# Narrow group inputs and a new order of the weight banks in the experts of a transformer block

**Profiler page.** How to read it: one execution, slowest core, us unless ns; L and a number is a source line. 1 busy time by engine, 2 the same in 40 slices (tenths; PEclk the granted TensorE clock), 3 DMA queues, 4 the chain that set the end, 5 groups by cost and what they waited for, 6 DMA issues and landing times. The chain is left out here.

```text
span 886.4 us, 14122 instructions
## 1 busy us (share of the span) xinstructions
PE 710.2 (80%) x5129; PEld 539.8 (61%) x5129; DVE 519.7 (59%) x934; ACT 363.3 (41%) x678; POOL 308.5 (35%) x246
## 2 busy tenths in 40 slices
PE   2757848998789987799969997566969649999997
PEld 2446726775457764577735553356844538888886
DVE  3863676685537764477746750418583366666664
ACT  1341433565435653456635554105451123334330
POOL 2010883685546774356754555003010200000000
PEclk9976957998899997899979999768989669999999
DMA  9621053221352311632118510212650122433300
GB/s 309 234 72 43 18 113 95 60 59 36 102 158 65 71 37 54 187 76 58 42 27 241 152 28 1 40 47 71 205 157 1 15 72 89 130 103 98 98 1 24
DMA packets 47292, 77.32 MB, mean 87 GB/s; under 512 B 15024, under 2 KB 27328, under 8 KB 47008
## 3 DMA queue, kind: packets, MB, share of 16 engines
q1 hardware_dynamic: 45328, 73.78, 29.7%
q10 hardware_dynamic: 1904, 2.74, 0.9%
HBM read 39.80 MB, written 5.24 MB: 51 GB/s over the span
## 5 line engine op out<-in xcount | busy, mean ns | idle before, releaser
L705 POOL TENSOR_TENSOR probs_pair_sum<-probs 128x512 f32<-128x512 f32 x128 | 169.0, 1335 | 170.5 <-PE ps_o L988 165.5
L830 DVE TENSOR_REDUCE row_max<-ps_m 128x1 f32<-128x512 f32 (+1 forms) x256 | 168.4, 682 | 80.3 <-PE ps_m L949 79.1
L759 ACT ACTIVATE probs<-ps_e 128x512 f32<-128x512 f32 x256 | 148.2, 597 | 142.8 <-PE ps_e L965 140.0
L949 PE MATMUL ps_m<-k_stack,q_group 96*128 96x512 f32 (+1 forms) x256 | 117.0, 470 | 13.5 <-DVE row_max L830 8.9
L965 PE MATMUL ps_e<-q_group,k_stack 99*128 99x256 f32 x512 | 114.6, 308 | 13.6 <-DVE q_group L844 9.6
L965 PEld LDWEIGHTS ps_e<-q_group,k_stack 99*128 99x128 f32 x512 | 93.7, 200 | 44.0 <-issue 14.0
L681 POOL TENSOR_TENSOR k_rstd<-k_var,minus_half 128x16 f32<-128x16 f32 x32 | 93.9, 2933 | 2.5
L978 PE MATMUL ps_o<-probs,v 128*32 128x256 f32 x1024 | 82.0, 410 | 0.0
L949 PEld LDWEIGHTS ps_m<-k_stack,q_group 96*128 96x128 f32 x256 | 51.0, 205 | 46.0 <-DVE row_max L830 21.2
L925 PE MATMUL ps_kv<-w_group,ctx_T_hi 128*128 128x256 f32 x232 | 45.3, 300 | 11.5 <-DMA b_group<-b_scratch 8.9
L988 PE MATMUL ps_o<-probs_pair_sum,ones_hd 128*32 128x256 f32 x512 | 52.7, 395 | 0.8 <-POOL probs_pair_sum L705 0.8
(11 more groups left out here) (348 smaller groups left out, 1390.4 us busy)
## 6 DMA issues: line engine op xcount, KB each, us to landing
k_stack<-k_T_hi SPq DMA_DIRECT2D x128, 128.0 KB, 2.4
k_stack<-k_T_lo SPq DMA_DIRECT2D x64, 128.0 KB, 2.5
v<-v_new SPq DMA_DIRECT2D x12, 512.0 KB, 4.5
down_rows<-L_ffn_down_proj_w SPq DMA_DIRECT2D x8, 704.0 KB, 7.3
w_in_rows<-L_attn_W_in SPq DMA_DIRECT2D x18, 256.0 KB, 2.7
ctx_in<-ctx SPq DMA_DIRECT2D x8, 512.0 KB, 12.4
gate_rows<-L_ffn_gate_proj_w SPq DMA_DIRECT2D x8, 512.0 KB, 3.8
up_rows<-L_ffn_up_proj_w SPq DMA_DIRECT2D x8, 512.0 KB, 5.0
```

The source lines that it names most:

```text
L705: pool.tensor_tensor(prs[:, pair % 2, :], probs(n * UN + 2 * j), probs(n * UN + 2 * j + 1), ALU.add).then_inc(s["pair_ready"], 1)
L759: act.activation(probs(i), ps_e[u % 2][:], ACT.Exp).then_inc(s["p_ready"], 1)
L830: dve.reduce_max(mx[:, t, kb:kb + 1], ps_m[u % 2][:, 0:keys_in(kb)], AX.X).then_inc(s["mx_ready"], 1)
L949: pe.matmul(ps_m[u % 2][:, 0:m], qg[0:3 * HD, h, t * P:(t + 1) * P], kst[h % 2][0:3 * HD, kb * BK:kb * BK + m], start=True, stop=True).the ...
```

**Timings so far.**

| what | before |
|---|---|
| median of 3 runs (lowest to highest) | 886.54 us (886.12 to 886.61) |
| profiled execution, its own time | 888.15 us |
| its span in the trace | 886.4 us |
| TensorE matmul busy | 710.2 us (80%) |
| TensorE weight loads busy | 539.8 us (61%) |
| VectorE busy | 519.7 us (59%) |
| ScalarE busy | 363.3 us (41%) |
| GpSimd busy | 308.5 us (35%) |
| granted TensorE clock, mean | 0.899 |

**Computes.**

```python
scores = softmax(x @ gate_w.T, axis=-1)
topk_w, topk_idx = top_k(scores, 8)
w_e = zeros((N, 64)).at[arange(N)[:, None], topk_idx].add(topk_w)
flat = w_e[:, inv_map]                       # N x 8 groups x 8
scalar = flat.sum(-1)
soft = softmax(where(flat == 0, -1e9, flat), axis=-1)
xg = x[:, None, :] + einsum('ngi,ghi->ngh', soft, mask_up_w)
g = einsum('ngh,gih->ngi', xg, gate_proj_w)
u = einsum('ngh,gih->ngi', xg, up_proj_w)
d = einsum('ngi,ghi->ngh', silu(g) * u, down_proj_w)
y = einsum('ng,ngh->nh', scalar, d)
```

**Patch.** The group input becomes an fp32r matmul. Both of its operands are stacks of three pieces of eight rows each (softmax: high, low, high; mask weights: high, high, low), brought to 96 rows (zero rows in the softmax), transposed and copied out of PSUM in `route`: 32 transposes of 96 columns for the weights near its start and 16 for the softmax near its end. The masking and its eight VectorE products go. The mask weights are loaded during the mixer.

In `experts` only the eight gate and up banks are made a turn ahead; the three down banks of a group are made in its own turn. TensorE takes one bank between any two rounds of gate and up products, and the last banks between the pieces of the down products. VectorE's order is written out anew, and ScalarE makes the high part of the group input. The loops over pairs of groups are written out as straight code.

```diff
@@ route @@
         def _(pool):
             link = p.chain(pool, "r_pool_chain")
+            pool.memset(two_part(mst[:, MC * FG:, :, :]), 0.0).then_inc(s["zero_ready"], 1)
+            pool.memset(two_part(sst[:, :, 3:, :]), 0.0).then_inc(s["zero_ready"], 1)
...
         def _(act):
-            first = high_parts(act, keep, 0, 0)
+            first = high_parts(act, keep, 0, 0, 0, 2 * MC)
             act.wait_ge(s["gwT_ps"], 1)
             act.activation(gwT[:], ps_g[0][:, 0:MC * E].rearrange("p (c e) -> p c e", c=MC), ACT.Copy).then_inc(s["gwT_ready"], 1)
-            act.wait_ge(s["muT_ps"], 1)
-            act.activation(keep.muT[0:E, :], ps_g[3][0:E, :], ACT.Copy).then_inc(keep.muT_ready, 1)
+            act.wait_ge(keep.mu_in, 16 * MC)
+            for part in range(2):
+                act.activation(mst[:, 0:MC * FG, part, :], mu[:].rearrange("p c g i -> p (c g) i"), ACT.Copy).then_inc(s["muh_ready"], 1)
+            for g in range(FG):
+                act.wait_ge(s["muT_ps"], g + 1)
+                act.activation(keep.muT[:, g, :], ps_g[2 + g % 2][0:SK, :], ACT.Copy).then_inc(keep.muT_ready, 1)
...
-            steps(first, NT)
+            act.wait_ge(s["softh_ready"], 1)
+            act.activation(sst[:, :, 2, :], two_part(sst[:, :, 0, :]), ACT.Copy).then_inc(s["softl_ready"], 1)
+            for n in (0, 2):
+                act.wait_ge(s["softT_ps"], n + 1)
+                act.activation(keep.softz[:, 2 * n:2 * n + 2, :], ps_s[n][0:SK, :].rearrange("p (g l) -> p g l", g=2), ACT.Copy).then_inc(keep.softz_ready, 1)
...
         def _(dve):
...
             dve.tensor_scalar(hr[:], aggr[:, :, 1], 1e-5, None, ALU.add).then_inc(s["var_h"], 1)
+            dve.wait_ge(s["muh_ready"], 1)
+            dve.tensor_tensor(mst[:, 0:MC * FG, 2, :], mu[:].rearrange("p c g i -> p (c g) i"), two_part(mst[:, 0:MC * FG, 0, :]), ALU.subtract).then_inc(s["mul_ready"], 1)
             dve.wait_ge(s["rstd_h"], 1)
...
-            dve.tensor_tensor(soft[:], soft[:], bc(gsum[:], 2, GS), ALU.mult).then_inc(s["soft_ready"], 1)
-
-            dve.wait_ge(s["softT_ps"], 1)
-            dve.wait_ge(s["masks"], 1)
-            dve.tensor_copy(softT[:], ps_g[0][0:E, LQ:]).then_inc(s["softT_ready"], 1)
-            dve.wait_ge(s["softT_ready"], 1)
-            for g in range(FG):
-                dve.tensor_scalar(keep.softz[0:E, g * LQ:(g + 1) * LQ], softT[:], gmask[:, g:g + 1], None, ALU.mult).then_inc(keep.softz_ready, 1)
-            steps(first, NT)
-            dve.wait_ge(s["zero_ready"], 1)
+            dve.tensor_tensor(sst[:, :, 0, :], soft[:], bc(gsum[:], 2, GS), ALU.mult).then_inc(s["softh_ready"], 1)
+            link(dve.tensor_tensor(soft[:], soft[:], bc(gsum[:], 2, GS), ALU.mult))
+            dve.wait_ge(s["softh_ready"], 1)
+            dve.tensor_tensor(sst[:, :, 1, :], soft[:], two_part(sst[:, :, 0, :]), ALU.subtract).then_inc(s["softl_ready"], 1)
+            for n in (1, 3):
+                dve.wait_ge(s["softT_ps"], n + 1)
+                dve.tensor_copy(keep.softz[:, 2 * n:2 * n + 2, :], ps_s[n][0:SK, :].rearrange("p (g l) -> p g l", g=2)).then_inc(keep.softz_ready, 1)
...
         def _(pe):
...
-            for c in range(MC):
-                last = pe.transpose(ps_g[3][0:E, c * P:(c + 1) * P], mu[:, c].rearrange("p g i -> p (g i)"), keep.ident[:])
-            last.then_inc(s["muT_ps"], 1)
-            first = turn_weights(pe, keep, 0, 0, 0)
+            pe.wait_ge(s["zero_ready"], 2)
+            pe.wait_ge(s["muh_ready"], 2)
+            pe.wait_ge(s["mul_ready"], 1)
+            for g in range(FG):
+                if g >= 2:
+                    pe.wait_ge(keep.muT_ready, g - 1)
+                for c in range(MC):
+                    at = (c * FG + g) * 3 * GS
+                    last = pe.transpose(ps_g[2 + g % 2][0:SK, c * P:(c + 1) * P], two_part(mst_all[:, at:at + SK]), keep.ident[:])
+                last.then_inc(s["muT_ps"], 1)
+            first = turn_weights(pe, keep, 0, 0, 0, 0, 2 * MC)
...
-            steps(first, NT)
+            pe.wait_ge(s["softl_ready"], 2)
+            for n in range(4):
+                for g in (2 * n, 2 * n + 1):
+                    for t in range(QT):
+                        col, at = (g - 2 * n) * LQ + t * P, (t * FG + g) * SK
+                        last = pe.transpose(ps_s[n][0:SK, col:col + P], two_part(sst_all[:, at:at + SK]), keep.ident[:])
+                last.then_inc(s["softT_ps"], 1)
...
@@ experts: ScalarE @@
+            inputs_high(0)
+            down = high_parts(act, keep, 0, 0, 2 * MC, NT)
+            for g in range(FG):
+                ahead = high_parts(act, keep, g + 1, 1 - g % 2, 0, 2 * MC) if g + 1 < FG else iter(())
+                steps(down, 1)
+                silu(g, 0)
+                steps(down, 2)
+                silu(g, 1)
+                steps(ahead, 2)
+                silu(g, 2)
+                steps(ahead, 3)
+                if g + 1 < FG:
+                    inputs_high(g + 1)
+                steps(ahead, 3)
+                down = high_parts(act, keep, g + 1, 1 - g % 2, 2 * MC, NT)
...
@@ experts: VectorE @@
+            dve.wait_ge(keep.scal_ready, 1)
+            inputs(0)
+            inputs_low(0)
+            down = low_parts(dve, keep, 0, 0, 2 * MC, NT)
+            for g in range(FG):
+                more = g + 1 < FG
+                ahead = low_parts(dve, keep, g + 1, 1 - g % 2, 0, 2 * MC) if more else iter(())
+                steps(down, 1)
+                gated(g, 0)
+                steps(down, 2)
+                gated(g, 1)
+                steps(ahead, 2)
+                gated(g, 2)
+                steps(ahead, 2)
                 if more:
                     inputs(g + 1)
...
+                    steps(ahead, 1)
+                    inputs_low(g + 1)
+                steps(ahead, 1)
+                add_output(g, 0)
+                steps(ahead, 1)
+                add_output(g, 1)
+                steps(ahead, 1)
+                down = low_parts(dve, keep, g + 1, 1 - g % 2, 2 * MC, NT)
...
@@ experts: TensorE @@
+            def output(g, t, inner, last_inner):
+                j = g % 2
+                for i in inner:
+                    pe.wait_ge(s["al_ready"], g * FT + i + 1)
+                    for n, (a, b) in enumerate(((ah, dh[j]), (al, dh[j]), (ah, dl[j]))):
+                        last = pe.matmul(ps_y[t][:], a[0:rows[i], i, t * P:(t + 1) * P], b[0:rows[i], i, :], start=i == 0 and n == 0, stop=i == FT - 1 and n == 2)
+                if last_inner:
+                    last.then_inc(s["y_ps"], 1)
...
+            pe.wait_ge(keep.muT_ready, FG)
+            inputs(0)
+            down = turn_weights(pe, keep, 0, 0, 0, 2 * MC, NT)
+            for g in range(FG):
+                more = g + 1 < FG
+                ahead = turn_weights(pe, keep, g + 1, 1 - g % 2, (g + 1) // 2, 0, 2 * MC) if more else iter(())
+                banks_at = iter([down, down, down, ahead, ahead, ahead])
                 pe.wait_ge(s["xl_ready"], g + 1)
...
+                    gate_up(g, i, 0)
+                    steps(next(banks_at), 1)
+                    gate_up(g, i, 1).then_inc(s["gu_ps"], 1)
+                    steps(next(banks_at), 1)
                 if more:
                     inputs(g + 1)
-                for _ in ahead:
-                    pass
+                steps(ahead, 1)
+                pe.wait_ge(s["wt_lo"], (g + 1) * NT)
                 for t in range(QT):
...
+                    output(g, t, range(FT - 1), False)
+                    steps(ahead, 1)
+                    output(g, t, (FT - 1,), True)
+                    steps(ahead, 1)
...
-    keep.muT = f.sb("mask_up_T", [P, DM])
-    keep.softz = f.sb("group_softmax_rows", [P, FG * LQ])
+    keep.muT = f.sb("mask_up_rows_T", [SK, FG, DM], F32R)
+    keep.softz = f.sb("group_softmax_rows", [SK, FG, LQ], F32R)
```

More of the change, by code:

```diff
@@ L1190, in _ @@
             sp.dma_start(keep.wo[:], io["L0_attn_W_out"].rearrange("(c p) n -> p c n", p=P)).then_inc(keep.w_out_in, 16)
+            for c in range(MC):
+                sp.dma_start(keep.mu[:, c], io["L0_ffn_mask_up_w"][:, c * P:(c + 1) * P, :].rearrange("g p i -> p g i")).then_inc(keep.mu_in, 16)
         @block.gpsimd
@@ L1596, in route @@
         gwT = p.sb("gate_T", [P, MC, E])
-        mu = p.sb("mask_up_rows", [P, MC, FG, GS])
+        mu = keep.mu
         idx = p.sb("expert_index", [E, E], I32)
@@ L1614, in route @@
         gsum = p.sb("group_sum", [P, QT * FG])
-        gmask = p.sb("group_rows", [E, FG])
-        softT = p.sb("group_softmax_T", [E, LQ])
+        sst = p.sb("group_softmax_stack", [P, QT * FG, SR, GS], F32R)
+        mst = p.sb("mask_up_stack", [P, MC * FG + 3, 3, GS], F32R)
         ps_h = [p.ps(f"ps_h{i}", [P, DM]) for i in range(2)]
         ps_g = [p.ps(f"ps_gt{i}", [P, DM]) for i in range(4)]
-        names = ("gw_in mu_in idx_in pool_c masks row_ready var_h rstd_h hn_ready hT_ps hT_ready gwT_ps gwT_ready lg_ps lgm_ready "
```

(161 more changed lines are left out.)

**After the run.** The edit saved 0.76% of the run time.

| what | before | after |
|---|---|---|
| median of 20 executions each | 887.82 us | 881.71 us |
| lowest to highest | 883.61 to 892.86 us | 875.55 to 886.78 us |
| ratio after to before, 95% interval | | 0.9924 (0.9902 to 0.9946) |
| first profiled execution, its own time | 888.15 us | 876.56 us |
| its span in the trace | 886.4 us | 874.9 us |

The kernel became 0.76% faster, about 6.7 us. The forecast was 12.5 us less, 874, and the measured median lies above its range. The first trace after is of one of the quickest executions, 5 us under the median, so the difference of the two first spans, 11.5 us, is not the gain. Where the other 5 us go is the question of the experiments.

A forecast was written before the change was run, and what follows sets the result against it. The prediction took TensorE to bound the experts, busy 18.38 of a 19.36 us turn. Turns -13.0, last down banks +1.35, first input -1.9 and route +1 sum to -12.5, or 874.0 us, range 869.5 to 879.5.

The forecast's parts named there:

- a turn of the experts falls from 19.36 to 17.5 us: Experts: input matmuls lose 1.27 us, the bank wait 0.95, 0.4 is given back; 1.85 less in each of seven intervals, 13.0 in all.
- both savings: Experts, each turn: 1.27 us goes from the input matmuls and 0.95 from the wait for the third down bank's buffer.
- VectorE's order costs some 0.4 us: Experts: VectorE must fit over 13 us of work into TensorE's 17.1 in a fixed order, so 0.4 is given back.
- the last turn pays 1.35 us for its own down banks: End of the experts: the last turn makes three down banks of about 0.45 us itself, +1.35.
- `route` and the first input together gain 0.9 us: Route: +4 us at the start, -3 at the end, so +1; first input from 3.38 to about 1.1, less 0.4, so -1.9.
- nothing changes ahead of `route`: Stages ahead of route, mixer included: the prediction's sum has no term for them.
- a wait that goes: Route: the wait for the mask weights goes, counted with the masking products and down banks within -3 us at the end.
- The forecast's way to a slower kernel: VectorE's order holds TensorE up in the experts, cold transposes of about 12 us lengthen route: about 892 us; slower 0.04.

**Why the gain was half of the forecast.**

The main cause: besides the experts and `route`, the change moves the four loads of the mask weights from the start of `route` to the end of the stage of the mixer's projections, and that costs about 5 us in a stage that the forecast never looked at. Put alone into the kernel before, this move makes it slower by 0.41% (interval 0.15 to 0.68%), about 3.6 us, although `route` gives 1.8 us back. Taken out of the changed kernel, by issuing them in the next stage, where SyncE is free, the kernel is 1.02% faster than before (0.65 to 1.4%) in place of 0.76% (0.54 to 0.98%). The intervals of these last two overlap; the traces separate them. From the last high part of the mixer's input weights to the first statistics of `route`, three traces without the early loads (two of the kernel before, one of the changed kernel with the loads moved on) take 61.2, 62.1 and 62.5 us, five traces with them 64.6, 66.5, 67.9, 68.0 and 68.1: means of 61.9 and 67.0, 5.1 us apart. Most of that, 3.4 to 4.9 us, arises in the first 28 us behind the last activation of the projections, where the three traces agree to 0.01 us. The forecast of 12.5 less 5.1 is 7.4; measured were 6.7. Another 1.3 us of the distance to 874 is the base, which was 886.54 us over three runs and 887.82 over twenty.

How the loads cost it. SyncE issues them behind a load of 2 MB and is held for 7.8 to 8.3 us, about 2 us for each load of 32 KB in runs of 32 bytes; it reaches the end of the stage last, 1.4 to 1.9 us after the others would have left, and they all wait. That is the smaller part. TensorE has then been idle for 2.7 to 3.3 us instead of 1.3, and in all five traces with the early loads its first eight 128x512 matmuls of the next stage take 5.4 to 6.1 us, in all three without them 3.68. With the loads alone added to the kernel before, the granted clock of the first ten microseconds is 0.68 and not 0.89, that is mostly 1.2 and not 2.4 GHz, and the stage from there to `route` takes 62.2 us in place of 57.8. That the longer idle time is what lowers the clock here is read from these eight traces; it was not tried by itself, and the length of the idle time is not all of it: the second such group of eight matmuls stood behind 2.8 us of idle time in every trace, and took 3.67 us in five of them and 5.1 to 5.4 in three.

The Trainium skill, page "DMA: Bandwidth & Descriptors", section "Issuing engines are not separate DMA queues", says that the time a sequencer takes to initiate a DMA is usually small relative to the DMA itself. The trace agrees for the 2 MB load, whose issue takes 0.39 us of 8.0 to landing, and not for these: about 2 us of a median 6.4 to landing.

Point by point, what the forecast said:

- That a turn of the experts falls from 19.36 to 17.5 us, because the fp32r input takes 0.5 instead of 1.76 and the wait for the third down bank goes: right, 17.4 to 17.5. From the first gate product of the first turn to that of the last the kernel before took 136.9 us and the changed one 124.1, 12.8 less against 13.0 forecast.
- That both savings simply add: right for the whole, wrong for its parts. With the narrow input and the old order the turn was 18.71 us, 0.65 and not 1.27 less, and TensorE's idle time grew from 0.98 to 1.38 us, at the wait for the third down bank; only with the down banks spread between the products and VectorE's new order did the rest come.
- That VectorE's order costs some 0.4 us above TensorE's own 17.1: the sum was right, and the size a little under it, between 0.14 us (TensorE's idle time in a turn) and 0.3 (from issuing the input matmuls twice). The chain through the activation, the group input's sum, its high part on ScalarE (1.07 us, 0.70 before on VectorE) and its low part ends the turn; with 0.5 us more of TensorE work the turn grew by 0.2 only.
- That the last turn pays 1.35 us for its own down banks: 1.2 (from its first product to its last sum 14.5 us, 13.3 before).
- That `route` and the first input together gain 0.9 us: 1.4 in the first traces (35.9 to 34.6 us from the first statistics to the first product), 1.0 in the second. In the first traces `route` grew by 0.9 (1 forecast) and the first input with its parts fell by 2.3 (1.9 forecast). The transposes of the mask weights took 6.1 us, at a granted clock of 0.50 in the first 3 us and 0.99 in the rest, and not 32 times 0.26.
- That nothing changes ahead of `route`: this step failed. The forecast booked the early mask weights as a wait that goes, and put the cost of their issue at the new place at nothing without a reason. It is a term of +5.1 us that was left out of the sum.

The forecast's way to a slower kernel, that VectorE's new order would hold TensorE as long as the bank wait did, did not come about.

What stays open: with the loads moved on, the kernel gains 1.02% with an interval that reaches 1.4%, while the traces put the gain from `route` on at 11.6 us, 1.3% (191.4 us to the end on the mean of two traces before, 179.8 on that of three after); the runs do not settle whether a microsecond or two is lost elsewhere. One such place is the very end: SyncE waited 1.7 us for the last store of the output to land in six traces, and 3.2 and 4.1 us in two, the first of the changed kernel and the one with the loads moved on; why is open. Executions of either kernel spread over some 10 us, and part of that lies in the mixer's first part, which took 63.2 us in one trace of either kernel and 65.8 to 66.5 in the other six of the eight.

**What to carry to other kernels.**

A load that is moved earlier is paid for by the engine that issues it: read in the timeline what that engine does next, and above all whether a stage ends there for all engines. Put small strided loads where the issuing engine has nothing else to do for long, not last before a stage's end. Before a forecast, go through the diff for every instruction that changes its stage, and give each a row of the trace at the new place; and compare more than one trace of a kernel whose executions spread, since the first one after this change fell 11.5 us below the first one before: its mixer's first part was 2.6 us quicker by luck, and that covered what the early loads cost it.

**What the runs showed of the hardware.**

- The issue of a load does not take the same time everywhere: 0.39 us for 2 MB in long runs, 0.9 us for 32 KB in runs of 32 bytes at the start of `route` (four in 3.56), about 2 us for the same load behind the 2 MB one (four in 7.8 to 8.3) and 2.8 us behind the ten loads of the first experts' weights (four in 11.29).
- A delay of 1.6 us at the end of a stage cost 6.0 us up to `route` in one pair of traces (68.1 and 62.1 us, the kernel before with and without the early loads); over all eight traces 5.1 in the mean. The eight 128x512 matmuls that open the next stage took 3.68 us where TensorE had been idle for 1.3 us, and 5.4 to 6.1 where it had been idle for 2.7 to 3.3. The next such eight, behind 2.8 us of idle time in every trace, took 3.67 us in five and 5.1 to 5.4 in three.
